# Dense matmuls ahead of edge transposes, applies moved to ScalarE and dense groups redistributed in a four-block graph network

## The chip, the cores and the metric

One core of one Trainium2 chip runs the whole program. The metric is the time of the device in microseconds (us) for one execution. TensorE (PE) does matmuls and transposes, VectorE (DVE) and ScalarE (ACT) elementwise work and statistics, GpSimd (POOL) issues gathers and scatters by index, SyncE (SP) issues the other transfers. The engines run in parallel, each its own instructions strictly in the order of the program, and meet only at semaphores.

## What is computed

The input has 100,000 nodes of 128 features and 25,000 edges sorted by destination. Four blocks follow each other, each as `x = x + block(relu(layernorm(x)))`:

```
L0: 3 layers  msg = relu(h[src] + edge_attr @ We + be); z = h + segment_sum(msg, dst)
              z = relu(z @ W1 + b1) @ W2 + b2; batch norm over nodes; h = relu(z) + 0.1 * h
L1: 3 layers  x = segment_mean(x[src], dst)
L2: attention logits = leaky(sum(Q[dst] * K[src]) * scale + edge_attr @ We), exp(logit - max),
              divided by the segment sum, times V[src], summed by dst; relu([x, agg @ Wo + bo] @ Wm + bm)
L3: m = weight * relu(h[src] @ W1 + b1); relu(segment_sum(m, dst) @ W2 + b2) + h
```

Only rows that are the destination of an edge get anything by the edges in L1 to L3. For all other nodes these blocks are dense: L0's end, two small products, two layer norms and three sums.

## The kernel before

After L0 the kernel runs seven stages: `leave`, three `mean` stages (one function, called with r = 0, 1, 2), `logits`, `softmax` and `last_layers`. A stage opens its own buffers and semaphores and ends in a barrier over all engines. Each is a loop over 25 rounds g (`GE`) of 1024 edges (in `logits` 28 turns with the drain); a chunk c is 512 of them, or four tiles of 128x128.

The dense work of the nodes that no edge needs ahead of time is put beside the edge work. The class `Rest` cuts it into units m of 1024 nodes; a dense group is 2048 nodes, two units. The tuple `shares` says how many groups each of the first six stages takes. `rest.when(g, turns)` spreads the n units and 5 more pipeline steps evenly over the rounds, at most one step j in a round, so some rounds have none. Step j does different things for different units: `act_a` turns loaded z for unit j+2, copies h for j-1 and x1 for j+1 out of PSUM and takes the root of the variance of j; `pe_a` transposes the normed rows of j-1 (L1716) and sums x1 of j+1 (L1723 to L1729); `dve_a` makes x3 of j-2 (L1664), its sum with the bias row (L1669) and the statistics of 16 tiles (L1683); `act_b` does the applies (L1645, L1652), `pe_b` the product of j-1 (L1740), `dve_b` the last sum (L1699) and the scale (L1706, L1708). `pe_a`'s transposes go to a PSUM bank whose last content is read by x3, so they wait for it:

```python
pe.wait_ge(self.normed, 2 * m + c + 1)
reuse(pe, self.x3_ready, 2 * (m - 1) + c + 1)      # m = j - 1
```

In a `mean` round VectorE scans two chunks (L2004), TensorE transposes the result (L2040, semaphore `turned`) as each scan is done, then comes `pe_a`, the transposes of the rows gathered for the next round (`turn_sources`, L2031), and `pe_b`. VectorE scans, does `dve_a`, multiplies the transposed rows by the counts (L2012), and does `dve_b`. In `softmax` VectorE multiplies exp by v (L2381), scans four times (L2389); TensorE transposes and picks the sums (L2418, L2419), then `pe_a`, `pe_b`; ScalarE does `act_a`, the exp of the next round (`powers`, L2359), `act_b`.

In `logits` VectorE's order in a turn is: sum and statistics of the gathered rows, `dve_a`, scale and apply (L2232 to L2238), the product of q and k (L2245), slope and maximum of the turn before (L2249 to L2256), `dve_b`. GpSimd gathers 16 tiles a round into two buffers, and may refill one when ScalarE's applies of two rounds before have read it (`normed_d`). SyncE loads the edge attributes (`load_attr`) ahead of its stores; that load waits for the last product of the turn before.

In `last_layers` a round has 1024 edges: chunks 0 and 1 are the destination rows, 2 and 3 the rows gathered by source. `turn` transposes summed rows (L2649), ScalarE's `sums_t` copies them (L2526), `mix` multiplies (L2655 to L2661), VectorE's `third` makes x3 (L2577). Statistics, root and apply (`ln_sums` L542 to L551, `ln_root` L556, `ln_apply` L560 to L566) are done for eight tiles at a time, apply on VectorE. `turn_sources` (L2668), `sources` (L2541), `first_product` (L2674), `first_relu` (L2531), `weigh`, `sum_up`, `second_product` (L2679), `second_relu` (L2536), `turn_out` (L2685) and `result` (L2598) follow, one round later. GpSimd gathers eight tiles of the next round and scatters eight of the round before (L581, L2470). TensorE's order in a round is turn and mix of chunks 0 and 1, the source part of round g-1, turn and mix of chunks 2 and 3, the output part of g-1.

## Time and profile before

| | us |
|---|---|
| median of 3 runs | 6620.99 (6617.37 to 6625.24) |
| the profiled execution's own time | 6593.16 |
| its span | 6591.3 |
| `leave` (8 groups) | 407.6 |
| `mean` 0, 1, 2 (9, 9, 8 groups) | 280.9, 299.1, 313.7 |
| `logits` (9 groups) | 666.5 |
| `softmax` (6 groups) | 404.5 |
| `last_layers` | 575.3 |

The stage times run from the first instruction of one stage to the first of the next. Over the whole span TensorE is busy 68%, VectorE 65%, ScalarE 55%, GpSimd 44%; the mean granted TensorE clock is 0.877.

How to read the rows below. A row of the timeline is: start in us from the span's start, duration in us, engine, line of the kernel, operation, output and input by name, size and type, number of instructions put together, and in brackets how long the engine had been idle before and what released it. A row of the windows is: stretch, its length, busy us (and number of instructions) of PE, PE's weight loads, DVE, ACT and POOL, granted TensorE clock (1.00 is 2.4 GHz, 0.50 is 1.2 GHz), busy share of the DMA engines, GB/s. Digits of names are left out, so all `mean` stages have the prefix `a_`, `softmax` has `s_`, `logits` `q_`, the last layers `z_`.

### The profile page before, as it was taken

Reading aid. Unit: us, or ns where it says so; the run is one execution under the profiler, and the core shown is the slowest. Engines: PE = TensorE matmul, PEld = TensorE weight load, DVE = VectorE, ACT = ScalarE, POOL = GpSimd, SP = SyncE. Lnnn points to the kernel's source line nnn. Section 1 sums busy time; section 2 is a strip of 40 time slices with the busy share of each in tenths; the row PEclk is TensorE's granted clock in tenths of the full one; section 3 lists DMA queues with packets and bytes.
Section 4 is the critical chain, followed back from the end, with each engine's and each line's share of the span. In section 5 each row is a group of like instructions: output and inputs, shape, how many; then the busy total and the mean of one; then the engine's idle time right before and its main releaser. Section 6 shows DMA issues by size and latency. Waiting matters only on the chain. (4 is left out here: it accounts for less than half of the span.)

```text
span 6591.3 us, 76375 instructions
## 1 busy us (share of the span) xinstructions
PE 4498.5 (68%) x18682; PEld 2770.9 (42%) x18875; DVE 4287.8 (65%) x12063; ACT 3628.3 (55%) x6938; POOL 2922.2 (44%) x2810
## 2 busy tenths in 40 slices
PE   4357757886776776776777565868675777566776
PEld 4323323442322332332333454657553554455664
DVE  3268857885664333665333686969694777577887
ACT  0046645555765555776555695858464666353322
POOL 5677647774713332002333000057667664003776
PEclk9988989998998898999888787979787888667998
DMA  4267766886997887998999997767886666555664
GB/s 59 42 216 281 280 217 236 284 290 249 348 346 272 297 298 263 352 360 300 319 320 309 381 398 272 271 213 244 294 286 238 236 248 220 199 181 172 199 207 143
DMA packets 592824, 1703.87 MB, mean 259 GB/s; under 512 B 170172, under 2 KB 174033, under 8 KB 582788
## 3 DMA queue, kind: packets, MB, share of 16 engines
q1 hardware_dynamic: 502788, 1557.06, 66.8%
q0 software_dynamic: 89600, 141.92, 7.7%
q8 instruction: 161, 2.64, 0.2%
q14 instruction: 275, 2.25, 0.1%
HBM read 930.95 MB, written 770.40 MB: 258 GB/s over the span
## 5 line engine op out<-in xcount | busy, mean ns | idle before, releaser
L1447 POOL DMA_INDIRECT o_sums<-agg,src_e x600 | 618.9, 1032 | 1400.2 <-POOLq L122 746.4
L1968 POOL DMA_INDIRECT a_sums<-agg,src_e x400 | 434.6, 1087 | 895.8 <-POOLq L122 765.7
L762 PE MATMUL psum<-o_d_hid,w 128*128 128x512 f32 x496 | 314.1, 767 | 273.9 <-ACT o_d_zo L729 273.9
L1513 DVE TENSOR_TENSOR o_xs<-h_src,psum 128x512 f32<-128x512 f32 x150 | 97.0, 684 | 549.0 <-PE psum L1526 489.1
L743 DVE BATCH_NORM_STATS2 stat_all<-psum 128x6 f32<-128x512 f32 x392 | 261.1, 691 | 273.2 <-PE psum L762 272.6
L581 POOL DMA_INDIRECT z_sums<-agg,src_e x200 | 216.1, 1081 | 487.3 <-POOLq L122 415.5
L762 PEld LDWEIGHTS psum<-o_d_hid,w 128*128 128x128 f32 x496 | 102.2, 227 | 452.5 <-issue 448.1
L762 PE MATMUL psum<-i_d_hid,w 128*128 128x512 f32 x288 | 169.0, 717 | 174.6 <-ACT i_d_zo L729 174.6
L733 ACT ACTIVATE o_d_hid<-psum,cols 128x512 f32<-128x512 f32 x248 | 170.4, 687 | 205.1 <-PE psum L762 196.3
L1214 POOL DMA_INDIRECT dst_e<-table,gdst_i x200 | 217.8, 1089 | 131.4 <-issue 67.0
L2091 POOL DMA_INDIRECT q_got_rows<-x2d,dst_e x200 | 207.8, 1039 | 151.0 <-ACT q_xn L2187 66.8
L938 POOL DMA_INDIRECT i_got_rows<-in_x,gdst_i x200 | 201.0, 1005 | 117.7 <-issue 84.4
L1434 POOL DMA_INDIRECT src_e<-table,src_i x200 | 199.4, 997 | 118.8 <-issue 60.3
L756 PE MATMUL psum<-o_d_hin,w 128*128 128x512 f32 x496 | 242.3, 610 | 1.7
L404 POOL DMA_INDIRECT table<-num_i,put_i x200 | 204.5, 1022 | 83.8 <-issue 83.8
L938 POOL DMA_INDIRECT i_got_rows<-in_x,src_i x200 | 211.0, 1055 | 60.9 <-issue 57.3
L2091 POOL DMA_INDIRECT q_got_rows<-agg,src_e x200 | 208.7, 1043 | 60.9 <-issue 60.9
L723 ACT ACTIVATE o_d_zin<-o_d_zin,norm_c,norm_a 128x512 f32<-128x512 f32 x248 | 187.5, 804 | 87.0 <-DMA o_d_zin<-zd 86.5
L2040 PE MATMUL psum<-ident,a_run 128*128 128x128 f32 x600 | 118.7, 331 | 169.9 <-DVE a_run L2004 169.8
L2470 POOL DMA_INDIRECT out<-z_res,put_i x200 | 199.5, 998 | 78.5 <-issue 57.0
L2004 DVE TENSOR_TENSOR_SCAN a_run<-a_kept,a_run,a_h 128x512 f32<-128x512 bf16 x147 | 188.7, 1284 | 67.4 <-ACT a_h L1978 38.5
L1344 DVE TENSOR_TENSOR i_msg<-h_src,psum 128x512 f32<-128x512 f32 x100 | 68.1, 687 | 228.3 <-issue 145.8
(461 smaller groups left out, 14702.7 us busy)
## 6 DMA issues: line engine op xcount, KB each, us to landing
zd<-o_d_zo SPq DMA_DIRECT2D x194, 512.0 KB, 8.3
o_d_zin<-zd SPq DMA_DIRECT2D x124, 512.0 KB, 6.5
o_d_hin<-hd SPq DMA_DIRECT2D x124, 512.0 KB, 4.6
hd<-o_d_hin SPq DMA_DIRECT2D x124, 512.0 KB, 7.2
zd<-i_d_zo SPq DMA_DIRECT2D x100, 512.0 KB, 7.6
he<-i_ht SPq DMA_DIRECT2D x75, 512.0 KB, 6.1
agg<-i_rows SPq DMA_DIRECT2D x75, 512.0 KB
ze<-i_hid SPq DMA_DIRECT2D x75, 512.0 KB
```

Of the source, the lines that this page charges most:

```text
L404: pool.indirect_dma_start(table[:, :], bass.IndirectOffsetOnAxis(ap=put_i[:, t:t + 1], axis=0), num_i[:, t:t + 1], None, bounds_check=N - ...
L581: pool.indirect_dma_start(sums[:, t, :], None, of[:, :], bass.IndirectOffsetOnAxis(ap=src_e[:, c:c + 1], axis=0), bounds_check=LAST_ZR, oo ...
L743: dve.bn_stats(stat_all[:, 2 * (self.first + m) + c, :], self.p2[:, c, :]).then_inc(self.counted, 1)
L756: pe.matmul(self.p1[:, c, :], w1[:, l, :], self.hin[:, j % 3, c, :], start=True, stop=True).then_inc(self.mm1, 1)
L762: pe.matmul(self.p2[:, c, :], w2[:, l, :], self.hid[:, c, :], start=True, stop=True).then_inc(self.mm2, 1)
L938: pool.indirect_dma_start(got_rows[:, s, 8 * k + t, :], None, x[:, :], bass.IndirectOffsetOnAxis(ap=of[:, c:c + 1], axis=0), bounds_check= ...
L1214: pool.indirect_dma_start(dst_e[:, t:t + 1], None, table[:, :], bass.IndirectOffsetOnAxis(ap=gdst_i[:, t:t + 1], axis=0), bounds_check=N - ...
L1434: pool.indirect_dma_start(src_e[:, t:t + 1], None, table[:, :], bass.IndirectOffsetOnAxis(ap=src_i[:, t:t + 1], axis=0), bounds_check=N - ...
L1447: pool.indirect_dma_start(sums[:, g % 2, t, :], None, agg[0][:, :], bass.IndirectOffsetOnAxis(ap=src_e[:, c:c + 1], axis=0), bounds_check= ...
L1968: pool.indirect_dma_start(sums[:, g % 2, t, :], None, of[:, :], bass.IndirectOffsetOnAxis(ap=src_e[:, c:c + 1], axis=0), bounds_check=LAST ...
L2091: pool.indirect_dma_start(got_rows[:, g % 2, 8 * k + t, :], None, of[:, :], bass.IndirectOffsetOnAxis(ap=ids[:, c:c + 1], axis=0), bounds_ ...
L2470: pool.indirect_dma_start(out[:, :], bass.IndirectOffsetOnAxis(ap=put_i[:, at:at + 1], axis=0), res[:, t, :], None, bounds_check=N - 1, oo ...
```

## The change

Five edits. In `mean` and in `softmax` TensorE does `pe_a` of a round ahead of the edge transposes instead of behind them. In `logits` VectorE does slope and maximum right behind `dve_a`, and SyncE issues `load_attr` behind the stores and the dense steps. In `last_layers` x3 has two buffers, the statistics of all 16 tiles are taken at once, and both applies are done on ScalarE with the Relu in them; VectorE's sum of the applied rows with x3 comes a round later (`parts`). The shares of dense groups become 8, 10, 10, 9, 8, 4.

```diff
@@ -2033,6 +2033,8 @@
 
                 turn_sources(0)
                 for g in range(GE):
+                    for j in rest.when(g, GE):
+                        rest.pe_a(pe, j)
                     for c in range(2):
                         pe.wait_ge(scanned, 2 * g + c + 1)
                         reuse(pe, row_ready, 2 * (g - 1) + c + 1)
@@ -2040,8 +2042,6 @@
                             t = pe.transpose(bank[0][:, 2 + c, i * P:(i + 1) * P], run[:, g % 2, c, i * P:(i + 1) * P],
                                              ident[:, :])
                         t.then_inc(turned, 1)
-                    for j in rest.when(g, GE):
-                        rest.pe_a(pe, j)
                     turn_sources(g + 1)
                     for j in rest.when(g, GE):
                         rest.pe_b(pe, j)
@@ -2136,14 +2136,14 @@
                 for g in range(TURNS):
                     if has(g + 1):
                         load_x(g + 1)
-                    if g and has(g):
-                        load_attr(g)
                     if has(g):
                         store_d(g)
                     if has(g - 1):
                         store_x(g - 1)
                     for j in rest.when(g, TURNS):
                         rest.sp_step(sp, j)
+                    if g and has(g):
+                        load_attr(g)
                     if has(g - 2):
                         store_h(g - 2)
                         store_v(g - 2)
@@ -2227,6 +2227,17 @@
                                                  ALU.add).then_inc(var_ready, 1)
                     for j in rest.when(g, TURNS):
                         rest.dve_a(dve, j)
+                    m = g - 2
+                    for c in range(2 if has(m) else 0):
+                        dve.wait_ge(raw_ready, 2 * m + c + 1)
+                        dve.scalar_tensor_tensor(lr[:, m % 2, c, :], lr[:, m % 2, c, :], 0.2, lr[:, m % 2, c, :], ALU.mult,
+                                                 ALU.max).then_inc(lr_ready, 1)
+                    if has(m):
+                        dve.wait_ge(lr_ready, 2 * m + 2)
+                        dve.wait_ge(peaked, 2 * m + 1)
+                        dve.tensor_reduce(peak[:, 1:2], lr[:, m % 2, :, :], axis=AX.XY, op=ALU.max).then_inc(peaked, 1)
+                        dve.wait_ge(peaked, 2 * m + 2)
+                        dve.tensor_tensor(peak[:, 0:1], peak[:, 0:1], peak[:, 1:2], ALU.max).then_inc(peaked, 1)
                     if has(g):
                         dve.wait_ge(sd_ready, g + 1)
                         steps.did(dve.reciprocal(mv[:, 4, :], mv[:, 3, :]))
...
@@ -2408,6 +2408,8 @@
             @block.tensor
             def _(pe):
                 for g in range(GE):
+                    for j in rest.when(g, GE):
+                        rest.pe_a(pe, j)
                     for c in range(2):
                         pe.wait_ge(scanned, 2 * g + c + 1)
                         pe.wait_ge(scannedx, 2 * g + c + 1)
@@ -2420,8 +2422,6 @@
                                           start=True, stop=True)
                         t.then_inc(turned, 1)
                     for j in rest.when(g, GE):
-                        rest.pe_a(pe, j)
-                    for j in rest.when(g, GE):
                         rest.pe_b(pe, j)
 
 
@@ -2431,17 +2431,16 @@
...
-            sums, xin, x3 = tmp("sums", [P, 16, P]), tmp("xin", [P, 16, P]), tmp("x3", [P, 16, P])
+            sums, xin, x3 = tmp("sums", [P, 16, P]), tmp("xin", [P, 16, P]), tmp("x3", [P, 2, 16, P])
-            st = [tmp(f"st{k}", [P, 8, 6]) for k in range(2)]
-            mv = [tmp(f"mv{k}", [P, 5, 8]) for k in range(2)]
+            st, mv = tmp("st", [P, 16, 6]), tmp("mv", [P, 5, 16])
...
@@ -2554,12 +2553,23 @@
                         edges(g - 1)
                     sums_t(g, 2)
                     sums_t(g, 3)
-                    act.wait_ge(var_ready, 2 * g + 1)
-                    ln_root(act, mv[0], 8, sd_ready)
+                    act.wait_ge(var_ready, g + 1)
+                    ln_root(act, mv, 16, sd_ready)
                     for c in range(0 if start(g) else 2):
                         second_relu(g - 1, c)
-                    act.wait_ge(var_ready, 2 * g + 2)
-                    ln_root(act, mv[1], 8, sd_ready)
+                    act.wait_ge(scaled, g + 1)
+                    for c in range(2):
+                        reuse(act, turned_s, 2 * (g - 1) + c + 1)
+                        for t in range(8 + 4 * c, 12 + 4 * c):
+                            a = act.activation(xn[:, :, :].rearrange("p c (t f) -> p (c t) f", f=P)[:, t - 8, :],
+                                               x3[:, g % 2, t, :], ACT.Relu, bias=mv[:, 0, t:t + 1], scale=mv[:, 4, t:t + 1])
+                        a.then_inc(normed, 1)
+                    for c in range(2):
+                        reuse(act, part_ready, 2 * (g - 1) + c + 1)
+                        for t in range(4 * c, 4 * c + 4):
+                            a = act.activation(hn[:, t, :], x3[:, g % 2, t, :], ACT.Relu, bias=mv[:, 0, t:t + 1],
+                                               scale=mv[:, 4, t:t + 1])
+                        a.then_inc(applied, 1)
 
                 edges(GE - 1)
                 for c in range(2):
@@ -2567,14 +2577,14 @@
 
             @block.vector
             def _(dve):
-                steps = Steps(dve, own, 2 * LN_STEPS)
+                steps = Steps(dve, own, 1 << 20)
                 dve.memset(carry[:, :], 0.0).then_inc(carried, 1)
 
                 def third(g, c):
                     dve.wait_ge(mixed, 4 * g + c + 1)
                     dve.wait_ge(loaded_x[c // 2], 16 * g + 16)
-                    dve.wait_ge(part_ready if c < 2 else normed, 2 * g)
-                    dve.scalar_tensor_tensor(flat(x3, c), bank[0][:, 2 + c % 2, :], 0.0, flat(xin, c), ALU.max,
+                    reuse(dve, part_ready if c < 2 else normed, 2 * (g - 2) + 2)
+                    dve.scalar_tensor_tensor(flat(x3[:, g % 2, :, :], c), bank[0][:, 2 + c % 2, :], 0.0, flat(xin, c), ALU.max,
                                              ALU.add).then_inc(x3_ready, 1)
 
                 def weigh(g, c):
@@ -2597,44 +2607,38 @@
                         dve.wait_ge(put, 128 * g)
                         dve.tensor_tensor(flat(res, c), flat(part, c), bank[1][:, 3 * c, :], ALU.add).then_inc(res_ready, 1)
 
-                def normalise(g, k):
-                    dve.wait_ge(sd_ready, 2 * g + k + 1)
-                    if k:
-                        dve.wait_ge(turned_s, 2 * g)
-                        ln_apply(dve, steps, xn[:, :, :].rearrange("p c (t f) -> p (c t) f", f=P), x3[:, 8:16, :],
-                                 mv[k], 8, normed)
-                    else:
-                        ln_apply(dve, steps, hn, x3[:, 0:8, :], mv[k], 8, applied)
-
-                @groups(dve, GE, written=2)
-                def _(g):
-                    steps.at(g)
+                def parts(g):
+                    for c in range(2):
+                        dve.wait_ge(applied, 2 * g + c + 1)
+                        reuse(dve, res_ready, 2 * (g - 1) + c + 1)
+                        dve.tensor_tensor(flat(part, c), flat(hn, c), flat(x3[:, g % 2, :, :], c), ALU.add).then_inc(part_ready, 1)
+
+                for g in range(GE):
                     third(g, 0)
                     third(g, 1)
-                    dve.wait_ge(x3_ready, 4 * g + 2)
-                    ln_sums(dve, steps, x3[:, 0:8, :], st[0], mv[0], 8, var_ready)
-                    if not start(g):
+                    if g:
                         weigh(g - 1, 0)
                         weigh(g - 1, 1)
                         sum_up(g - 1)
                     third(g, 2)
                     third(g, 3)
                     dve.wait_ge(x3_ready, 4 * g + 4)
-                    ln_sums(dve, steps, x3[:, 8:16, :], st[1], mv[1], 8, var_ready)
-
-                    normalise(g, 1)
-                    normalise(g, 0)
-                    if not start(g):
+                    reuse(dve, normed, 2 * (g - 1) + 2)
+                    reuse(dve, applied, 2 * (g - 1) + 2)
+                    ln_sums(dve, steps, x3[:, g % 2, :, :], st, mv, 16, var_ready)
+                    if g:
+                        parts(g - 1)
+                    dve.wait_ge(sd_ready, g + 1)
+                    steps.did(dve.reciprocal(mv[:, 4, :], mv[:, 3, :]))
+                    steps.sync()
+                    dve.tensor_tensor(mv[:, 0, :], mv[:, 0, :], mv[:, 4, :], ALU.mult).then_inc(scaled, 1)
+                    if g:
                         result(g - 1)
-                    for c in range(2):
-                        dve.wait_ge(applied, 2 * g + c + 1)
-                        reuse(dve, res_ready, 2 * g + c - 1)
-                        dve.scalar_tensor_tensor(flat(part, c), flat(hn, c), 0.0, flat(x3, c), ALU.max,
-                                                 ALU.add).then_inc(part_ready, 1)
 
                 for c in range(2):
                     weigh(GE - 1, c)
                 sum_up(GE - 1)
+                parts(GE - 1)
                 result(GE - 1)
 
             @block.tensor
@@ -2724,7 +2728,7 @@
                 into(l, h_src, 0, INTO[l])
             sources(l, h_src, INTO[l], GD - INTO[l])
             batch_norm(l)
-    shares = (8, 9, 9, 8, 9, 6)
+    shares = (8, 10, 10, 9, 8, 4)
     begins = [sum(shares[:k]) for k in range(6)]
     assert sum(shares) == GD
     leave(begins[0], shares[0])
```

Left out: the lines of `logits` that the moved block leaves behind, and the names of semaphores.

## Rows read from the trace of the kernel before

**Rows 1.** Busy time by stage (windows): softmax, then the last layers.
```profile
5611.50:6016.00 404.50, 236.19 (x1332) 214.46 (x1344) 291.18 (x628) 193.76 (x357) 0.00 (x0) 0.66 0.49 175
...
6016.00:6591.30 575.30, 425.37 (x2651) 329.25 (x2700) 459.77 (x1476) 162.04 (x301) 415.62 (x400) 0.94 0.60 189
```

**Rows 2.** Timeline of one full round of the second mean stage.
```profile
4541.54 2.70 DVE L2004 TENSOR_TENSOR_SCAN a_run<-a_kept,a_run,a_h 128x512 f32<-128x512 bf16 x2
...
4541.57 3.19 ACT L1645 ACTIVATE a_d_xn<-a_d_x,a_d_mv 128x128 f32<-128x128 f32 x8 [0.29 <-DVE a_d_mv L1708]
...
4544.16 1.26 DVE L1664 SCALAR_TENSOR_TENSOR a_d_x<-psum,a_d_x 128x512 f32<-128x512 f32 x2
...
4544.97 1.23 PE L1716 MATMUL psum<-ident,a_d_xn 128*128 128x128 f32 x8
...
4550.60 1.28 DVE L2012 TENSOR_TENSOR a_rows<-psum,rcount 128x512 f32<-128x512 f32 x2
...
4551.32 1.04 PE L2031 MATMUL psum<-ident,a_sums 128*128 128x128 f32 x8
...
4553.46 1.28 DVE L2004 TENSOR_TENSOR_SCAN a_run<-a_kept,a_run,a_h 128x512 f32<-128x512 bf16 x1
```

**Rows 3.** Timeline, SyncE: row stores around a round without dense work, first mean stage.
```profile
4187.86 0.32 SPq L1938 DMA_DIRECT2D agg<-a_rows  x1
...
4204.08 0.32 SPq L1938 DMA_DIRECT2D agg<-a_rows  x1
```

**Rows 4.** Two neighbouring rounds of the first mean stage (windows).
```profile
4229.59:4242.34 12.75, 10.89 (x66) 8.60 (x66) 11.69 (x34) 10.03 (x23) 0.00 (x0) 0.87 0.88 290
...
4242.34:4254.19 11.85, 10.60 (x77) 8.81 (x77) 11.60 (x35) 9.92 (x23) 0.00 (x0) 1.00 0.75 265
```

**Rows 5.** Timeline, softmax: a round without and one with dense work.
```profile
5761.26 1.30 DVE L2381 TENSOR_TENSOR s_ev<-s_ex,s_ev 128x512 f32<-128x512 f32 x2 [1.64 <-ACT s_ex L2359]
...
5771.52 1.28 DVE L2381 TENSOR_TENSOR s_ev<-s_ex,s_ev 128x512 f32<-128x512 f32 x2
...
5775.27 0.45 PE L2418 MATMUL psum<-ident,s_run 128*128 128x128 f32 x1 [5.61 <-DVE s_runx L2389]
...
5779.75 0.45 PE L1716 MATMUL psum<-ident,s_d_xn 128*128 128x128 f32 x1
...
5792.04 1.30 DVE L2381 TENSOR_TENSOR s_ev<-s_ex,s_ev 128x512 f32<-128x512 f32 x2 [1.64 <-ACT s_ex L2359]
```

**Rows 6.** Timeline, GpSimd in the logits: gathers that waited, two rounds apart.
```profile
5352.97 1.45 POOL L2091 DMA_INDIRECT q_got_rows<-x2d,dst_e  x1 [4.91 <-ACT q_xn L2187]
...
5404.62 1.45 POOL L2091 DMA_INDIRECT q_got_rows<-x2d,dst_e  x1 [9.20 <-ACT q_xn L2187]
```

**Rows 7.** Timeline of the last layers: first, one middle, and last round.
```profile
6033.56 0.69 DVE L2577 SCALAR_TENSOR_TENSOR z_x<-psum,z_xin 128x512 f32<-128x512 f32 x1 [1.31 <-PE psum L2661]
...
6307.44 0.69 DVE L2577 SCALAR_TENSOR_TENSOR z_x<-psum,z_xin 128x512 f32<-128x512 f32 x1 [1.31 <-PE psum L2661]
...
6310.26 0.69 ACT L2536 ACTIVATE z_hid<-psum,gcols 128x512 f32<-128x512 f32 x1 [1.28 <-PE psum L2679]
...
6310.55 0.17 DVE L551 SCALAR_TENSOR_TENSOR z_mv<-z_mv 128x8 f32<-128x8 f32 x1
...
6311.41 2.16 DVE L566 TENSOR_SCALAR z_xn<-z_x,z_mv 128x128 f32<-128x128 f32 x8
...
6312.13 1.08 ACT L2526 ACTIVATE z_agg_t<-psum 128x512 f32<-128x512 f32 x2 [0.99 <-PE psum L2649]
...
6316.73 1.13 PE L2668 MATMUL psum<-ident,z_xn 128*128 128x128 f32 x8
...
6323.73 0.66 PE L2649 MATMUL psum<-ident,z_sums 128*128 128x128 f32 x4 [2.18 <-DMA z_sums<-agg,src_e]
...
6328.42 0.69 DVE L2577 SCALAR_TENSOR_TENSOR z_x<-psum,z_xin 128x512 f32<-128x512 f32 x1 [1.31 <-PE psum L2661]
...
6546.65 0.69 DVE L2577 SCALAR_TENSOR_TENSOR z_x<-psum,z_xin 128x512 f32<-128x512 f32 x1 [1.31 <-PE psum L2661]
```

More of the change, by code:

```diff
@@ L2245, in _ @@
                         dve.tensor_tensor(qk[:, c, :], qk[:, c, :], bank[0][:, 2 + c, :], ALU.mult).then_inc(qk_ready, 1)
-                    m = g - 2
-                    for c in range(2 if has(m) else 0):
-                        dve.wait_ge(raw_ready, 2 * m + c + 1)
-                        dve.scalar_tensor_tensor(lr[:, m % 2, c, :], lr[:, m % 2, c, :], 0.2, lr[:, m % 2, c, :], ALU.mult,
-                                                 ALU.max).then_inc(lr_ready, 1)
-                    if has(m):
-                        dve.wait_ge(lr_ready, 2 * m + 2)
-                        dve.wait_ge(peaked, 2 * m + 1)
-                        dve.tensor_reduce(peak[:, 1:2], lr[:, m % 2, :, :], axis=AX.XY, op=ALU.max).then_inc(peaked, 1)
-                        dve.wait_ge(peaked, 2 * m + 2)
-                        dve.tensor_tensor(peak[:, 0:1], peak[:, 0:1], peak[:, 1:2], ALU.max).then_inc(peaked, 1)
                     for j in rest.when(g, TURNS):
@@ L2438, in last_layers @@
             weight, kept, carry = tmp("weight", [P, 2, CH]), tmp("kept", [P, 2, CH], BF16), tmp("carry", [P, 1])
-            st = [tmp(f"st{k}", [P, 8, 6]) for k in range(2)]
-            mv = [tmp(f"mv{k}", [P, 5, 8]) for k in range(2)]
-            (own, var_ready, sd_ready, normed, got_d, loaded_w, loaded_k, turned, t_ready, mixed,
+            st, mv = tmp("st", [P, 16, 6]), tmp("mv", [P, 5, 16])
+            (own, var_ready, sd_ready, scaled, normed, got_d, loaded_w, loaded_k, turned, t_ready, mixed,
              x3_ready, applied, turned_s, hs_ready, mm1, m1_ready, m2_ready, scanned, carried, mm2, hid_ready, turned_o,
              part_ready, res_ready, put) = (
-                sem(tag + n) for n in ("own", "var", "sd", "normed", "got_d", "loaded_w",
+                sem(tag + n) for n in ("own", "var", "sd", "scaled", "normed", "got_d", "loaded_w",
                                        "loaded_k", "turned", "t", "mixed", "x3", "applied", "turned_s", "hs", "mm1", "m1",
```

## The prediction, made before the changed kernel was run

> **What bounds the kernel now.** I read the busy time by stage first, then the timeline of single rounds on all engines, then the waits. All stages are loops of 25 rounds with a barrier at each end, so a stage costs its rounds. In softmax no engine is full: 404.5 us, the busiest engine VectorE 291.2 and TensorE 236.2 at a granted clock of 0.66 [rows 1]. The last layers take 575.3 us with VectorE at 459.8 and ScalarE at only 162.0 [rows 1]. Such figures hide the order in which the engines hand work on, so the timeline decides.
>
> A mean round with dense work runs from scan to scan in 11.92 us (4541.54 to 4553.46). The reader should see that VectorE starts the row products at 4550.60 and needs nothing from TensorE at that moment: the edge transposes were done between the scans and 4544.97, while TensorE would otherwise have waited for the x3 pieces that VectorE starts at 4544.16. The dense block of `pe_a` then takes 4544.97 to 4551.32, 6.35 us [rows 2]. VectorE is the bound there.
>
> A softmax round without dense work takes 10.26 us, one with it 20.52 [rows 5]. The long one is a chain: scans, edge transposes, `pe_a`, the copy of x1 on ScalarE, Sqrt, Exp, product, scans.
>
> In the last layers one middle round is 20.98 us (6307.44 to 6328.42). TensorE waits 2.18 us in it for gathered rows [rows 7], so GpSimd's gathers and scatters end it, and the compute chain has about 2 us of slack. From the first such piece (6033.56) to the last (6546.65) 24 rounds take 513.1, or 21.38 each [rows 7].
>
> **Means, the spread of units.** Shares 9, 9, 8 become 10, 10, 9; a group is two units, so there are six dense units more. A round without dense work and its successor take 16.22 us [rows 3]; two full ones take 23.8 by the 11.92 of [rows 2]. So a unit more in mid-stage is 7.6 by this pair. Four of the six land there; the other two make the first rounds of two stages start dense work one round earlier, where the stage still waits for its loads. I take 7.5 for the four and 2 for the two: **+34** (bounds 20 and 46).
>
> **Means, the order.** `pe_a` now stands ahead of the edge transposes, but its first transposes wait for `normed` and for `x3_ready` of the same round, which VectorE gives after the scans. ScalarE's eight applies and x3's first piece both end about 3.3 us into the round [rows 2]. So `pe_a` starts where it started before, and the two groups of edge transposes, some 0.5 us each and hidden until now, come behind its 6.35 us. Its end is 9.78 into the round; four transposes take about half of the 1.04 of eight [rows 2], plus a hand-over of 0.1 to 0.2: the row products start at 10.5 in place of 9.06. That is **1.45 us** in each round in which `pe_a` has both halves, n-2 of n units: 18, 18 and 16, 52 rounds, **+75**. Nothing on VectorE behind that wait can absorb it; the row products, the sum, the scale and the next scans are back to back. The gathers' transposes and the pieces h slip too, but the scans slip as much, so they stay covered.
>
> **Means, the clock.** TensorE's idle time of a round now lies in one piece, from the end of `pe_b` to x3. The two rounds of [rows 4] differ in this alone: 11.85 us at a clock of 1.00, 12.75 at 0.87. There the fall to 1.2 GHz cost 0.9 because VectorE's work hid some of it; in the new order `pe_a` is on the path. A half-speed stretch as long as that round's (0.26 of 12.75, 3.3 us) costs about 1.6 us. I take it in every second of the 52 rounds, 0.75 each: **+39** (bounds 0 and 83). The Trainium skill (TensorE: Matmul & The Clock Gate, What's actually happening) says that the throttled clock is the default and that activity releases it; the trace agrees as far as [rows 4] and softmax's 0.66 [rows 1] go, and the rule speaks against joining the gaps. Without it the term would be 0 and the sum 39 less.
>
> **Softmax.** The share falls from 6 groups to 4, 12 units to 8. Four rounds of 20.52 turn into rounds of 10.26: **-41** [rows 5]. In the full rounds that are left (seven) the order changes: edge transposes began at 5775.27, the dense ones at 5779.75, with 5771.52 as the round's start [rows 5]. Now `pe_a` waits for x3, behind two more scans and its own 0.6: about 6.7 into the round in place of 8.2. It takes 6.35, or near 8 at a low clock, and ends at 14.7. The edge group follows with 3.6 to 4.5 (4.48 by [rows 5], part of it at 1.2 GHz) to 18.6; then VectorE's maximum, reciprocal, rows, sums and scale, some 3.5 by my estimate from pieces of 0.6 each [rows 5]. That gives 22.1 and more, against 20.5. The table loads of Sqrt and Exp, which ended the old chain, fall under the edge group. I take +2 for seven rounds: **+14** (bounds 0 and +25). In the two rounds in which `pe_a` has only its x half it waits for nothing and frees ScalarE's copy early, some 4 us each: **-8**. Sum **-35**.
>
> **Logits.** Moving the 0.2-slope, maximum and `load_attr` earlier fills a wait and shortens no chain: rounds run over ScalarE's applies, the logit copy and TensorE. Two units fewer do not help either: around a round without dense work two rounds took 51.65 us by GpSimd's waits (5352.97 to 5404.62) [rows 6], against 49.4 for two at the stage's average (666.5 over 27 rounds with work), since the gather of one buffer, its landing and the way to the next `normed_d` are then the loop. Two more such pairs cost 4; some tenths in each full round come back. **0** (bounds -12 and +8). The SyncE stores moved ahead of `load_attr` only start earlier.
>
> **Last layers.** The two applies of 128x1024 leave VectorE, 2.16 each [rows 7], for ScalarE, where eight of the same shape take 3.19 [rows 2]. The Trainium skill (Trainium Architecture, The Big Picture, The five engines, in one table) holds ScalarE unsuited to simple arithmetic, up to about three times slower per element than VectorE; here the rows show 1.5 times, and the sum goes by them. What matters is what queues behind them. ScalarE now runs in order: the root of this round, `second_relu` of the round before, eight applies to xn, eight to hn, and only then `sums_t(g+1, 0)`, on which TensorE's `mix(g+1, 0)` waits, with `turn_sources(g)` behind it. From one end of the fourth x3 piece (6308.13) to the next:
> VectorE's statistics to the variance: 2.59 before for eight tiles (6308.13 to 6310.72), plus eight tiles of the same work 1.64, is 4.23; the root 0.42, to 4.65; `second_relu`, now queued behind the root, is 0.69, a wait of 1.28 for TensorE, 0.69, to 7.3; VectorE's `parts` and scale are ready by then; sixteen applies 6.3 (twice 3.19 less overlap), to 13.6; from `sums_t` to `turn_sources` 4.60 (6312.13 to 6316.73), to 18.15; from there to the next piece's end 12.38, less the 2.18 of the gather that would have landed, 10.2 [rows 7]. Sum **28.4 us** against 21.38: 24 times 7.0 is **+169**. GpSimd's loop (sixteen transfers, 20.8 to 21.4) no longer ends rounds. TensorE has nothing from about 9 to 14.3, so its clock falls in most rounds; at 1.6 a time, less the few rounds in which it did before, 1.5: **+36** (bounds 0 and 60). At the end the last round's applies to hn stand ahead of its `sources`: **+4**. Sum **+209**.
>
> **The sum.** 34 + 75 + 39 - 35 + 0 + 209 = **+322**. The profiled execution itself took 6593.16 (span 6591.3), 27.8 below the median of 6620.99; the difference is added to the median: **6943 us**, 4.9% slower.
>
> **Rivals.** *The mean rounds absorb the new order*: x3 and `normed` may come early enough for `pe_a` to begin before the scans end. For it: TensorE has idle time. Against it: the wait on `x3_ready` names this round's pieces. It drops 75 + 39: 6829. *The last layers hide the applies*: ScalarE is busy only 162 of 575 us, and if the queue behind the applies were not on the path GpSimd would still set 21.4: 6943 - 205 = 6738. Against it: the order written out above. *The busiest engine sets each round*: one mechanism, that waits between engines overlap across rounds by the double x3 and the buffers. Then means stay at VectorE's 11.9, softmax gains its 41, the last layers fall from 21.38 to GpSimd's 20.8: 34 - 41 - 14 = -21, 6600, faster. It decides only if the serial chains cost under a tenth of what I give them; the 2.18 us wait of [rows 7] is for it, the full softmax round, twice the sum of nothing but a chain, against it. *The clock stays low in nearly all rounds of both stages*: +44 in the means and +24 in the last layers, 7011.
>
> **Chances.** Forecast 0.62, clock low throughout 0.12, means absorb 0.12, last layers hide 0.08, busiest engine 0.06. The forecast's own range, from the bounds of clock and units, is 6870 to 7000. For 8 in 10 I reach to both neighbours: 6825 to 7015. A difference of 0.2% (13 us) is about what can be told from none. Faster comes from the last rival alone, with a chance of 0.06; the same 0.01; slower 0.93.
>
> **What would show it.** Row products in full mean rounds that start near 10.5, with an idle of VectorE ahead of them released by TensorE's edge transposes, and rounds of 13.3 to 15. Softmax near 370, with full rounds near 22. Last layers near 780: `sums_t(g+1, 0)` right behind sixteen applies, and TensorE's mix waiting 5 us for it. The prediction is wrong if VectorE shows no such idle, or if the last layers' rounds stay near 21.

## The result, and the profile after

The changed kernel takes **6941.4 us** (median of 4 runs, 6922.5 to 6954.0) against 6623.1 (6617.4 to 6631.7) for the kernel before on the same chip: ratio 1.049, 95% interval 1.047 to 1.051. It is slower by 318 us. Its profiled execution took 6938.16 us, with a span of 6936.4 and a mean granted clock of 0.856.

Stage by stage, from the first instruction of a stage to the first of the next, in us of one profiled execution each:

| | ahead | leave | mean0 | mean1 | mean2 | logits | softmax | last |
|---|---|---|---|---|---|---|---|---|
| before | 3643.7 | 407.6 | 280.9 | 299.2 | 313.6 | 666.6 | 404.4 | 575.3 |
| after | 3662.0 | 408.1 | 346.8 | 341.2 | 384.0 | 652.6 | 340.4 | 801.3 |
| difference | +18 | 0 | +66 | +42 | +70 | -14 | -64 | +226 |
| predicted | 0 | 0 | +148 for the three | | | 0 | -35 | +209 |

The part ahead of `leave` is the same code; over all profiled kernels of this study it varied from 3644 to 3676 us. The profile of before had the shortest, 19 us under the mean of the others, which may be most of the 28 us by which it lay under its median. So the difference of two medians and the summed differences of the stages in two profiles disagree by up to 16 us, here and in the experiments; the terms of the account below go by the stages.

Busy time by stage of the kernel after (windows, columns as in [rows 1]):

```profile
4070.10:4416.88 346.78, 244.10 (x1421) 206.13 (x1440) 254.29 (x717) 201.67 (x462) 0.00 (x0) 0.80 0.62 216
4416.88:4758.10 341.22, 238.01 (x1621) 205.29 (x1640) 256.47 (x718) 226.87 (x512) 222.88 (x200) 0.88 0.68 220
4758.10:5142.10 384.00, 256.20 (x1499) 219.88 (x1516) 269.73 (x707) 208.93 (x466) 221.25 (x200) 0.77 0.72 253
5142.10:5794.70 652.60, 449.70 (x1876) 285.05 (x1892) 420.67 (x1498) 374.61 (x845) 409.17 (x401) 0.84 0.67 234
5794.70:6135.10 340.40, 182.62 (x1088) 167.39 (x1096) 258.60 (x508) 142.70 (x257) 0.00 (x0) 0.64 0.52 184
6135.10:6936.40 801.30, 504.55 (x2651) 393.68 (x2700) 344.12 (x926) 304.86 (x676) 409.13 (x400) 0.82 0.42 136
```

The last row answers to the second of [rows 1]. VectorE is busy 344 us in place of 460, as the change intends, ScalarE 305 in place of 162, and only TensorE (505 us) and GpSimd (409 us) are busy for more than half of the stage. The work got lighter on the fullest engine and the stage took 39% longer: the sign of a chain. The same TensorE work took 505 us instead of 425, at a granted clock of 0.82 instead of 0.94.

A full round of the second mean stage after the change (timeline; answers to [rows 2]):

```profile
4646.93 2.70 DVE L2004 TENSOR_TENSOR_SCAN a_run<-a_kept,a_run,a_h 128x512 f32<-128x512 bf16 x2
4650.36 1.94 PE L1716 MATMUL psum<-ident,a_d_xn 128*128 128x128 f32 x8 [2.80 <-DVE a_d_x L1664]
...
4657.90 1.04 PE L2042 MATMUL psum<-ident,a_run 128*128 128x128 f32 x8
4658.54 1.29 DVE L2012 TENSOR_TENSOR a_rows<-psum,rcount 128x512 f32<-128x512 f32 x2 [2.47 <-PE psum L2042]
...
4661.40 2.70 DVE L2004 TENSOR_TENSOR_SCAN a_run<-a_kept,a_run,a_h 128x512 f32<-128x512 bf16 x2
```

`pe_a` starts 3.43 us into the round, as it did before (3.43 in [rows 2]), since it still waits for x3 and the normed rows. The edge transposes follow it, and VectorE has an idle time it never had: 2.47 us, released by L2042. The transposes of L1716 take 1.94 us where [rows 2] had 1.23: TensorE runs at 1.2 GHz after its 2.80 us of idle time (granted clock 0.50 from 4650.36 to 4652.30). This round takes 14.47 us. The round ahead of it has the same gap of 2.80 us and is at full speed throughout: VectorE's idle time is 1.20 there and the round takes 13.28. In the first mean stage that gap is 3.65 us and full rounds take 14.8 and 15.9 us in turn; in the third it is 4.01 us and they take 17.1.

The last layers, from one fourth x3 piece to the next (timeline; answers to [rows 7]):

```profile
6457.16 0.69 DVE L2587 SCALAR_TENSOR_TENSOR z_x<-psum,z_xin 128x512 f32<-128x512 f32 x1 [0.55 <-PE psum L2665]
...
6461.96 0.17 DVE L551 SCALAR_TENSOR_TENSOR z_mv<-z_mv 128x16 f32<-128x16 f32 x1
...
6462.17 0.31 ACT L556 ACTIVATE z_mv<-z_mv,eps 128x16 f32<-128x16 f32 x1 [8.73 <-DVE z_mv L551]
6462.39 0.67 ACT L2535 ACTIVATE z_hid<-psum,gcols 128x512 f32<-128x512 f32 x1
6463.20 2.05 PE L2683 MATMUL psum<-z_run,wg 128*128 128x512 f32 x2 [5.22 <-ACT z_hid L2535]
...
6465.28 0.69 ACT L2535 ACTIVATE z_hid<-psum,gcols 128x512 f32<-128x512 f32 x1 [2.23 <-PE psum L2683]
6465.87 3.18 ACT L2564 ACTIVATE z_xn<-z_x,z_mv 128x128 f32<-128x128 f32 x8
...
6468.95 3.17 ACT L2570 ACTIVATE z_hn<-z_x,z_mv 128x128 f32<-128x128 f32 x8
6472.03 1.05 ACT L2525 ACTIVATE z_agg_t<-psum 128x512 f32<-128x512 f32 x2
6472.75 0.77 PE L2664 MATMUL psum<-wm,z_hin 128*128 128x128 f32 x2 [3.90 <-ACT z_agg_t L2525]
```

Read ScalarE from top to bottom: 8.73 us idle for the variance, then root, two second relus with a wait between them, sixteen applies, and only then the copies (L2525) that TensorE waits for. TensorE has two gaps, 5.22 and 3.90 us, and the work behind each runs at half speed (granted clock 0.50 from 6463.20 to 6465.25, 0.63 from 6472.75 to 6477.00): 2.05 us for two products that take 1.10 at full speed, 0.77 for the first pair of the mix in place of 0.46. GpSimd, which ended the round before with a wait of TensorE on gathered rows [rows 7], now waits itself, 4.04 us in this round for VectorE's result. The next fourth piece starts at 6487.9, a round of 30.7 us.

In softmax VectorE's product with v marks the rounds, and ScalarE's copy of x1 shows how early it comes (timeline; answers to [rows 5]):

```profile
5835.62 1.28 DVE L2381 TENSOR_TENSOR s_ev<-s_ex,s_ev 128x512 f32<-128x512 f32 x2
...
5838.46 0.60 ACT L1630 ACTIVATE s_d_x<-psum 128x512 f32<-128x512 f32 x1 [14.88 <-PE psum L1729]
...
5845.16 1.28 DVE L2381 TENSOR_TENSOR s_ev<-s_ex,s_ev 128x512 f32<-128x512 f32 x2
...
5855.39 1.28 DVE L2381 TENSOR_TENSOR s_ev<-s_ex,s_ev 128x512 f32<-128x512 f32 x2
```

This round has only the x half of `pe_a` and takes 9.54 us, less than the 10.23 of the empty round behind it.

### The profile page after: what moved, and what is told of

Same layout as the page of the kernel before. It is cut to its first block and busy times, and to the rows that moved or that the text cites. A ratio compares the mean times of both kernels' runs of the same rounds, so it can differ in the third digit from the quotient of the medians.

```text
span 6936.4 us, 76215 instructions
## 1 busy us (share of the span) xinstructions
PE 4613.3 (67%) x18682; PEld 2872.8 (41%) x18875; DVE 4173.3 (60%) x11513; ACT 3767.1 (54%) x7305; POOL 2921.7 (42%) x2810
## 5 line engine op out<-in xcount | busy, mean ns | idle before, releaser
L2664 PE MATMUL psum<-wm,z_hin 128*128 128x128 f32 x800 | 183.4, 316 | 113.2 <-ACT z_agg_t L2525 112.9
L1645 ACT ACTIVATE a_d_xn<-a_d_x,a_d_mv 128x128 f32<-128x128 f32 x464 | 184.8, 480 | 98.0 <-DVE a_d_mv L1708 98.0
L1716 PE MATMUL psum<-ident,a_d_xn 128*128 128x128 f32 x464 | 101.5, 384 | 199.0 <-DVE a_d_x L1664 187.2
```

Of the source, the lines that this page charges most:

```text
L2664: pe.matmul(b[:, s], hin[:, c, s], wm[:, 0, :], start=False, stop=False)
```

## The experiments

All ratios are to the kernel before, run on the same chip in the same call, with 95% intervals. The first four kernels each hold one part of the change alone.

**The last layers alone.**

```diff
-                    act.wait_ge(var_ready, 2 * g + 1)
-                    ln_root(act, mv[0], 8, sd_ready)
+                    act.wait_ge(var_ready, g + 1)
+                    ln_root(act, mv, 16, sd_ready)
...   (all of last_layers as in the change; the rest as before)
```

> The kernel before with the last layers of the change and nothing else. Chain theory (ScalarE's sixteen applies stand ahead of the next round's first copy, so a round is 28.4 us plus 1.5 of clock in place of 21.4): 205 to 235 us slower, rounds of 30 to 31 us. Rival (the busiest engine sets the round, GpSimd at 20.8): 0 to 15 us faster, rounds near 21.

Measured: 1.034 (1.032 to 1.036), 221 us slower; its last stage takes 800.9 us and all others are as before. Two thirds of the loss stand by themselves here.

**The order of the mean stages alone.**

```diff
+                    for j in rest.when(g, GE):
+                        rest.pe_a(pe, j)
                     for c in range(2):
                         pe.wait_ge(scanned, 2 * g + c + 1)
...   (in mean; softmax as before, shares 8, 9, 9, 8, 9, 6)
```

> The kernel before with the dense block ahead of the edge transposes in the mean stages only, shares as before (46 full rounds). Chain theory: 1.4 us a full round from the order, and the fall of TensorE's clock on top: 46 times 1.4 is 64, with the clock 100 to 140 us slower. Without an effect of the clock: 60 to 70. Rival (means absorb the order): within 10 us of before.

Measured: 1.018 (1.016 to 1.020), 114 us slower; the three stages take 323.8, 335.0 and 365.0 us, together 130 more.

**The shares alone.**

```diff
-    shares = (8, 9, 9, 8, 9, 6)
+    shares = (8, 10, 10, 9, 8, 4)
```

> The kernel before with the new shares alone. Theory: means longer by 6 units at 4 to 7.5 us (+34), softmax shorter by four times 10.3 (-41), logits 0 to 5 longer: -15 to +5 us in all. Rival (logits get back what two units cost there, 25 us each for a full round): 30 to 50 us faster.

Measured: 0.995 (0.993 to 0.997), 31 us faster. By stage: means +30.2 (predicted +34), softmax -40.1 (-41), logits -14.2 (0). The logits are what I missed. Their last applies and the first instructions of the next stage (timeline, two rows each), before:

```profile
5569.29 3.18 ACT L2187 ACTIVATE q_xn<-q_got_rows,q_mv 128x128 f32<-128x128 f32 x8
...
5611.59 0.15 DVE L2373 TENSOR_SCALAR top<-top 128x1 f32<-128x1 f32 x1 [5.77 <-PEq L122]
```

and with the new shares:

```profile
5626.80 3.17 ACT L2187 ACTIVATE q_xn<-q_got_rows,q_mv 128x128 f32<-128x128 f32 x8
...
5660.37 0.15 DVE L2373 TENSOR_SCALAR top<-top 128x1 f32<-128x1 f32 x1 [5.76 <-PEq L122]
```

The drain, the time from these last applies to the next stage, falls from 42.3 to 33.6 us: with two units fewer spread over the 28 turns, one dense step less is left behind them. I had priced the middle of the stage and not its end. The other 5 us lie in the rounds.

**The order of softmax alone.**

```diff
+                    for j in rest.when(g, GE):
+                        rest.pe_a(pe, j)
                     for c in range(2):
                         pe.wait_ge(scanned, 2 * g + c + 1)
                         pe.wait_ge(scannedx, 2 * g + c + 1)
```

> The kernel before with the dense block ahead of the edge transposes in softmax only, shares as before (11 full rounds, of which most follow each other). Predicted at first: +2 us for each full round and -8 for the two rounds with only the x half: +14 us. As the changed kernel's trace shows it: full rounds within 0.5 us of before, three early rounds 7 to 10 us shorter each: 20 to 30 us faster.

Measured: 0.9955 (0.994 to 0.997), 32 us faster, of which 17.3 lie in its stage. Where the other 15 come from is not shown: the logits' stage of this profile is even 4 us longer than before, and the difference is of the size that the part ahead of `leave` varies by. The first three dense rounds fall from 16.95, 19.69 and 20.92 us to 9.24, 10.86 and 16.10; the full ones stay at 20.3 to 21.6, where before had 20.5 to 20.7.

**Which of ScalarE's work costs the last layers?** Three kernels hold the new last layers and one repair each. First the second relu ahead of the root:

```diff
-                    act.wait_ge(var_ready, g + 1)
-                    ln_root(act, mv, 16, sd_ready)
                     for c in range(0 if start(g) else 2):
                         second_relu(g - 1, c)
+                    act.wait_ge(var_ready, g + 1)
+                    ln_root(act, mv, 16, sd_ready)
```

> The kernel before with the changed last layers (221 us slower by themselves), and on ScalarE the second relu of the round before ahead of the root again. Chain theory: the applies start about 2 us earlier (they waited for the second relu's second half, which waited for TensorE), also less idle time of TensorE there: 35 to 75 us of the 221 come back. Rival (only the applies ahead of the next round's copy matter): 0 to 15 come back.

Measured: 1.030 (1.028 to 1.032), 191 us slower; the stage takes 763.6, 37 less than 800.9. Then the applies to hn behind the edge part of the next round:

```diff
                     if not start(g):
                         edges(g - 1)
+                        hn_apply(g - 1)
                     sums_t(g, 2)
                     sums_t(g, 3)
```

> The changed last layers with ScalarE's eight applies to hn moved behind the next round's sources and first relu, the other eight left where they are. Chain theory: 3.1 us a round from the order, 75 us, and up to 36 from the clock, as TensorE's gap shrinks from 4 to 1 us: 75 to 115 of the 221 come back. Rival (ScalarE's load, not its order): nothing comes back, since it does the same work.

Measured: 1.035 (1.033 to 1.036), 227 us slower; the stage takes 800.8. Nothing came back. And both:

> Both of these edits together. Chain theory: 24 rounds of about 23.5 to 25 us in place of 30.6, so 130 to 170 of the 221 come back, the stage stays 50 to 90 us above before. Rival (GpSimd's transfers set the round once the chain is below 21): all 221 come back.

Measured: 1.035 (1.033 to 1.037), 224 us slower; the stage takes 799.9, so that even the 37 us of the first repair are gone. Both forecasts of the chain theory missed (75 to 115 and 130 to 170 us were to come back), and the rival of the first, ScalarE's load and not its order, had the right number. The timeline of the deferred applies shows why the first of these two brought nothing:

```profile
6387.21 3.17 ACT L2552 ACTIVATE z_hn<-z_x,z_mv 128x128 f32<-128x128 f32 x8
...
6390.29 1.06 ACT L2525 ACTIVATE z_agg_t<-psum 128x512 f32<-128x512 f32 x2
...
6391.01 0.46 PE L2668 MATMUL psum<-wm,z_hin 128*128 128x128 f32 x2 [3.55 <-ACT z_agg_t L2525]
```

The applies now stand ahead of the copies of chunks 2 and 3, for which TensorE waits 3.55 us instead of 0.48. The same 3.2 us were moved from one place of a closed chain to another. That does not say why the earlier relu, worth 37 us by itself, is worth nothing here. The rounds of the change, of the deferred applies and of both repairs are all 30.72 us, at granted clocks of 0.83, 0.89 and 0.83; what makes them equal is not shown.

**The applies where ScalarE waits.** In the two kernels with deferred applies ScalarE is idle for 10.2 and 6.2 us behind those copies. So the applies went there, without and with the earlier relu:

```diff
                     if not start(g):
                         edges(g - 1)
-                        hn_apply(g - 1)
                     sums_t(g, 2)
                     sums_t(g, 3)
+                    if not start(g):
+                        hn_apply(g - 1)
```

> As the run before it, but with the root ahead of the second relu, as the change has it. Theory of the closed chain: the applies to hn leave the chain here as well, the queue of the second relu behind the root stays. Rounds of 27.5 to 29 us, last layers 705 to 740, 130 to 165 us slower than before. Rival (another limit): 200 to 225 slower.

> The new last layers alone, with the second relu ahead of the root, and with ScalarE's eight applies to hn put where ScalarE waits: behind its copies of the summed rows of chunks 2 and 3 of the next round, ahead of the second relu. There the profile of the same kernel with the applies two copies earlier shows ScalarE idle for 6.2 us a round, and they take 3.2. Theory (the last layers' rounds are one closed chain over all engines, and deferring the applies gave nothing because the new place, ahead of the copies of chunks 2 and 3, lies on the same chain): now 3.1 us a round leave the chain and TensorE's second gap, 3.55 us, shrinks to 0.5, which spares a half-speed stretch of 1 to 1.6 us. Rounds of 26 to 27.5 us against 30.7, the last layers 670 to 705 us against 801, and the kernel 95 to 130 us slower than before. Rival A (deferring gave nothing because something else sets the round, GpSimd's gathers and scatters or the two buffers of x3): rounds stay above 29, 180 to 225 us slower. Rival B (the clock alone lost it): nothing of the 3.1 us, only the half-speed stretch: 29 to 29.7 us a round, 175 to 195 slower.

Measured: root first 1.018 (1.016 to 1.020), 120 us slower; relu first 1.018 (1.016 to 1.020), 116 slower. The last stage takes 688.4 us in both, 112 less than with the same applies two copies earlier. That is 4.5 us a round, more than the 3.2 that left the chain. ScalarE does the same work as with the applies two copies earlier, so its load is ruled out. The closed chain holds, and no other limit stood near 30 us. The root-first kernel did better than my 130 to 165. A round of it (timeline):

```profile
6399.34 3.18 ACT L2552 ACTIVATE z_hn<-z_x,z_mv 128x128 f32<-128x128 f32 x8
...
6408.20 0.31 ACT L556 ACTIVATE z_mv<-z_mv,eps 128x16 f32<-128x16 f32 x1 [5.68 <-DVE z_mv L551]
...
6411.31 0.69 ACT L2535 ACTIVATE z_hid<-psum,gcols 128x512 f32<-128x512 f32 x1 [2.23 <-PE psum L2688]
...
6415.71 0.46 PE L2669 MATMUL psum<-wm,z_hin 128*128 128x128 f32 x2 [1.46 <-ACT z_agg_t L2525]
```

and of the relu-first one:

```profile
6395.11 0.31 ACT L556 ACTIVATE z_mv<-z_mv,eps 128x16 f32<-128x16 f32 x1 [1.50 <-DVE z_mv L551]
6396.68 3.18 ACT L2574 ACTIVATE z_xn<-z_x,z_mv 128x128 f32<-128x128 f32 x8 [1.27 <-DVE z_mv L2639]
...
6400.49 0.77 PE L2669 MATMUL psum<-wm,z_hin 128*128 128x128 f32 x2 [5.30 <-ACT z_agg_t L2525]
```

From the root to the first mix it is 7.51 us in the first and 5.38 in the second: the relu queue costs 2.1 us a round. But TensorE's first product pair of the mix took 0.46 us behind a gap of 1.46 and 0.77 behind one of 5.30. From that mix to the fourth x3 piece it is 14.35 us in the first kernel (6389.52 to 6403.87 a round earlier) and 15.71 in the second. So in this round the clock takes back 1.4 of the 2.1 us, and the round is 25.4 us. The two rounds behind it take 26.3 and 26.8 at a granted clock of 0.87 in place of 0.93, and this pattern repeats: on average it is 26.14 us a round with the earlier relu and 26.15 without. What the earlier relu wins is lost again, in rounds with a lower clock.

**The clock by itself.** To price it, TensorE got matmuls that compute nothing that is used, put into its gaps. In the mean stages (order alone):

```diff
                         rest.pe_b(pe, j)
+                        pe.wait_ge(row_ready, 2 * g + 1)
+                        for k in range(10):
+                            pe.matmul(bank[0][:, 2, :], three[:, :], c_parts..., start=True, stop=True)
```

> The new order of the mean stages alone (old shares), with ten matmuls of the bias rows (bf16, 128x512) put behind the last product of each round with dense work, into a bank whose content has been read: they compute nothing that is used and only keep TensorE busy in the 3 us in which it waits for the normed rows and x3. At full speed they take 2.1 us and fit in. The same kernel without them was 114 us slower than before, with full rounds of 13.3 us at full speed and 14.5 with a half-speed stretch. Theory (the part of the means' loss beyond 46 rounds times 1.45, some 50 us, is the clock that falls in the joined gap): nearly all full rounds at 13.3, the three stages 40 to 60 us shorter, the kernel 55 to 75 us slower than before. Rival (the rest is something other than the clock, late loads or late copies): no gain, 105 to 125 slower. Rival (the matmuls themselves end up on the path): slower than 125.

Measured: 1.010 (1.008 to 1.011), 63 us slower, where the same kernel without them was 114 slower; the three stages fall from 1023.8 to 960.9 us. The filler and the row products of three rounds in a row (timeline):

```profile
4469.97 2.32 PE L2050 MATMUL psum<-c_parts,three 128*128 128x512 bf16 x10
...
4479.95 1.29 DVE L2012 TENSOR_TENSOR a_rows<-psum,rcount 128x512 f32<-128x512 f32 x2 [1.20 <-PE psum L2042]
...
4493.23 1.29 DVE L2012 TENSOR_TENSOR a_rows<-psum,rcount 128x512 f32<-128x512 f32 x2 [1.20 <-PE psum L2042]
...
4506.51 1.29 DVE L2012 TENSOR_TENSOR a_rows<-psum,rcount 128x512 f32<-128x512 f32 x2 [1.19 <-PE psum L2042]
```

Nearly every full round of this second stage is now 13.28 us and the wait for the edge transposes 1.20; in the first stage they are 13.25 and 1.33. In the third the fillers leave 1.85 us of the gap uncovered, and the clock still falls in about every second round (windows, two rounds in a row):

```profile
4894.56:4910.69 16.13, 14.22 (x87) 11.37 (x89) 12.94 (x37) 11.11 (x26) 9.04 (x9) 0.89 0.77 278
4910.69:4925.17 14.48, 12.58 (x87) 10.00 (x89) 12.94 (x37) 10.99 (x26) 9.04 (x9) 1.00 0.84 306
```

So the loss of this order has two parts. The fillers gave back 63 us, which were clock. Of the 67 us that are left (960.9 less the 893.7 of before) most is order: rounds at full speed are 13.25, 13.28 and 14.48 us in the three stages where before had 11.84, 12.0 and 13.2, which is 1.3 to 1.4 a round or 60 to 64 us for 46. In the last layers (alone, with all applies where the change has them):

```diff
                     reuse(pe, x3_ready, 4 * g + c - 1)
+                    for k in range(0 if c else 14):
+                        pe.matmul(b, three[:, :], c_parts..., start=True, stop=True)
...
                         second_product(g, c)
+                        for k in range(0 if c else 20):
+                            pe.matmul(bank[1][:, 0, :], three[:, :], c_parts..., start=True, stop=True)
```

> The new last layers alone, with matmuls of the bias rows (bf16, 128x512) that compute nothing that is used, put where TensorE has its two gaps in a round: 14 of them ahead of the first mix of a round (gap of 3.9 us, they take 3.0 at full speed) and 20 between the two second products (gap of 5.1 us, 4.3 at full speed). The same kernel without them was 221 us slower than before, its rounds 30.7 us, and its profile shows 1.2 GHz from 6379 to 6382 and from 6399.5 to 6405 in such a round. Theory (the clock that falls in the gaps is a term of its own, predicted at 36 us): the mix of chunks 0 and 1 (5.2 us in place of some 4.4), the second product and the second relu behind it (3.3 in place of 2.2) come back to full speed, 1.5 to 2.2 us a round, the last layers 750 to 768 us in place of 801 and the kernel 170 to 190 us slower. Rival (the half-speed stretches lie beside other work): 210 to 230 slower. Rival (the fillers delay the real work): over 230.

Measured: 1.031 (1.030 to 1.033), 202 us slower; the stage takes 771.2 us, 30 less. My 170 to 190 was too much and its rival's 210 to 230 too little. The rounds show why (timeline):

```profile
6374.55 0.69 DVE L2587 SCALAR_TENSOR_TENSOR z_x<-psum,z_xin 128x512 f32<-128x512 f32 x1 [0.20 <-PE psum L2667]
...
6402.75 0.69 DVE L2587 SCALAR_TENSOR_TENSOR z_x<-psum,z_xin 128x512 f32<-128x512 f32 x1 [0.55 <-PE psum L2667]
...
6432.68 0.69 DVE L2587 SCALAR_TENSOR_TENSOR z_x<-psum,z_xin 128x512 f32<-128x512 f32 x1 [0.55 <-PE psum L2667]
```

One round is 28.20 us, at full speed (granted clock 1.00); the next is 29.93 at 0.94, with a stretch at 1.2 GHz that begins 1.3 us into its mix. The two kinds alternate through the stage. I take the first as the chain's own length.

**A version that keeps what was good.** The new shares, the last layers and the logits as before, and in the mean stages and softmax only the x half of `pe_a` ahead of the edge transposes, its transposes of normed rows behind them, with ScalarE copying x1 first:

```diff
+                    for j in rest.when(g, GE):
+                        rest.pe_x(pe, j)
                     for c in range(2):
                         pe.wait_ge(scanned, 2 * g + c + 1)
...
                     for j in rest.when(g, GE):
-                        rest.pe_a(pe, j)
+                        rest.pe_t(pe, j)
```

> The kernel before with the new shares, and in mean and softmax the dense block cut in two: its x half, which waits for no x3, goes ahead of the edge transposes, its transposes stay behind them; ScalarE copies x1 first. Chain theory: the x half leaves the path. Softmax rounds with dense work fall from 20.5 to 15 to 17 us, the stage by 30 to 55 us below that of the new shares alone (364); means stay at VectorE's 11.9 a round or gain a little of the clock, 0 to -15. In all 60 to 100 us faster than before. Rival (dense work ahead of edge transposes costs in any form): means 50 to 140 us slower as in the changed kernel.

Measured: 6530.5 us, 0.988 (0.986 to 0.990), 85 us faster than before and 411 under the change. Against the shares alone the means take 15.7 us less and softmax 50.3 less (314.0 in place of 364.3). Its full dense rounds in softmax (timeline):

```profile
5793.16 1.28 DVE L2401 TENSOR_TENSOR s_ev<-s_ex,s_ev 128x512 f32<-128x512 f32 x2
...
5808.85 1.28 DVE L2401 TENSOR_TENSOR s_ev<-s_ex,s_ev 128x512 f32<-128x512 f32 x2
```

15.69 us, against 20.52 in [rows 5]: the half that waits for nothing fills TensorE's idle time during the scans, and the half that waits for x3 holds up nobody. The split and ScalarE's earlier copy were not run apart, so how they share the 50 us is open.

## Why the prediction held, and where its terms missed

The forecast of 6943 us met 6941.4, but not because each term was right: four misses nearly cancel (means +30, last layers +17, softmax -29, logits -14, together +4 us). The mechanism of the two large terms held; that the total came within 2 us is luck.

- **Means, the units** (+34): +30.2 with the shares alone. Held.
- **Means, the order** (1.45 us a round): 1.3 to 1.4 at full speed, 68 to 73 us for 52 rounds in place of 75. Held. Row products were forecast 10.5 us into the round; at full speed they start there (4506.51 less the scan's 4496.10 is 10.4), released by the edge transposes.
- **Means, the clock** (+39): the mis-sized term. In the change it is 178 less 30 and less 68 to 73, so 75 to 80 us, twice the forecast. With the order alone the fillers gave back 63 and did not reach all of it. I took a fall in every second round; the first stage alternates between 14.8 and 15.9 us with no full-speed round, and the third stays at 17.1, beyond the 13.3 to 15 forecast. The Trainium skill (TensorE: Matmul & The Clock Gate, What's actually happening) has the throttled state as the default, released by activity. By that rule the fillers alone must shorten the rounds, and the trace agrees: 14.5 and more back to 13.28 in the rows above, and 17.1 to 14.5 and 16.1 in the third stage.
- **Softmax, fewer units** (-41): -40.1. Held.
- **Softmax, the order** (+14 for full rounds, -8 for x-only rounds): -24 in its place. I had counted seven full rounds where eight units give six by the same n-2, and the first of the six has no x3 to wait for. So only five wait, and they came out at 19.9 to 21.4, not 22.1, while three early rounds, not two, wait for nothing. They won 7 to 10 us each, not 4: the x half hides under the scans whole, where I had priced only the copy that comes earlier.
- **Logits** (0): the orders changed nothing, 652.4 with the shares alone and 652.6 with all; the shares gave -14, 9 of it in the drain.
- **Last layers, the chain** (28.4 us a round): 28.20 at full speed with the fillers. Held. All steps are there in the order written out: root, second relu behind it, sixteen applies, copies, mix. The end of the stage (+4) came out at +4.5.
- **Last layers, the clock** (+36): mis-sized too. The 24 rounds of the change take 30.6 on average; less 28.2 that is 2.4 each, or 58 us. The fillers gave back 30 of them; the rest is worked out from the one kind of round that ran at full speed. I priced one gap in a round; the second, ahead of the second product, which I had as "a wait of 1.28", was 5.22 us long and made that wait 2.23.
- **The rivals.** Neither stage absorbed or hid its new order, and the busiest engine set nothing. "The clock stays low in nearly all rounds" was right about the clock: its extra 44 and 24 were 36 to 41 and 22 in fact. It missed in the total mostly by the 43 us that softmax and logits gave.

What stays open: the three mean stages differ in the gap ahead of `pe_a`, 3.65, 2.80 and 4.01 us, and the clock falls in nearly every full round of the first and third and in every second or third of the second. The longer gap goes with the lower clock, and filling it raised the clock in all three, but no run gave the stages equal gaps, and within the second stage gaps of 2.80 us ended at either clock. Open too is what holds rounds of different orders at 30.72 and at 26.15 us.

## What to carry to other kernels

Work that an engine in order is given lies on a chain as soon as anything queued behind it is waited for: before moving it, write out the round as a closed chain and look for the place where that engine waits; the same applies cost 112 us two copies earlier than there. Split a block that is moved forward into the half that waits for nothing and the half that waits, and move only the first. And give TensorE's gaps a price of their own at the old clock and at the new, for every gap in the round: here they were some 135 us of a loss of 318.

## What the runs showed of the hardware that I had not expected

- Two gaps in a round cost more than one of about the same sum. With the second relu first, the round had one gap of TensorE of 8.3 us and the stage took 763.6 us; with the applies deferred as well, the waiting stood as gaps of 5.15 and 3.55 us, and it took 799.9. The granted clock of a round is 0.83 and 0.88 in turn in the first kernel and 0.83 in every round of the second.
- Matmuls whose result is thrown away, 2.3 us a round, made three stages 63 us shorter, at a mean granted clock of 0.93, 0.91 and 0.88 in place of 0.79, 0.85 and 0.76.
- With a filler that left 1.96 us of a gap uncovered, the mix behind it ran at full speed throughout in one round (28.20 us) and fell to 1.2 GHz in the next (29.93): in equal rounds of one kernel the clock is not the same.
